# Routing logits of four feature blocks on four column groups, added up by a 128x16 matrix in the transposition

### What does this kernel compute?

```python
x = _layernorm(x + _L0_attn_ref(x, ...))        # linear attention, ends in O @ wo.T
# in _L0_ffn_ref, N = tokens, C = 2048 features, E = 16 experts
x = hidden_states.reshape(B * T, C)
logits = _l2norm(x, -1) @ _l2norm(sim_matrix, 0) - jax.nn.sigmoid(gates)
gated = jax.nn.relu(logits)
mask = _ste(gated)                              # or the best two, where no gate is open
masked_logits = jnp.where(mask > 0, gated, NEG_INF)
w = jax.nn.softmax(masked_logits, axis=-1) * (mask > 0)
q, k, v = (mix(q_proj), mix(k_proj), mix(v_proj))   # experts weighted with w
...
x = _layernorm(x + ffn(x))
```

### What was edited?

The sums `pS1` and `pS2` are made for each block as before. The logits of four blocks are made together behind the sums of the fourth: four f32 matmuls, each with 32 columns of `simn` (16 of the router and 16 of zero), write the partitions 0 to 31, 32 to 63, 64 to 95 and 96 to 127 of `pR`, so each goes to another column group of the array. `pR` then holds four partial logits of each expert. VectorE copies all 128 rows to `r128`. In place of transposing 48 rows with the identity, TensorE multiplies `r128` by `selg`, a 128x16 matrix with a one where the row modulo 32 is the column; this adds the four groups and puts tokens on partitions. The variance, which was copied into row 32 and transposed with the logits, is now transposed by four matmuls of its own from row 0 of `vb1`, and that copy is gone.

```diff
-                e.matmul(pR[:], simn[:, s, :], abuf[:, n % 20, :],
-                         start=(s == 0), stop=(s == 15)
                          ).then_inc(s_st, 1)
+                if s % 4 == 3:
+                    for g in range(4):
+                        mm = e.matmul(
+                            pR[32 * g:32 * g + 32, :],
+                            simn[:, s - 3 + g, :],
+                            abuf[:, (n - 3 + g) % 20, :],
+                            start=(s == 3), stop=(s == 15),
+                            skip_group_check=True)
+                    mm.then_inc(s_lg, 1)
...
                 for u in range(4):
-                    mm = e.transpose(pX[:, u, :],
-                                     r48[:, u * 128:(u + 1) * 128],
-                                     identf[0:48, 0:48])
+                    us = slice(u * 128, (u + 1) * 128)
+                    e.matmul(pX[:, u, 0:16], r128[:, us], selg[:],
+                             start=True, stop=True)
+                for u in range(4):
+                    us = slice(u * 128, (u + 1) * 128)
+                    mm = e.matmul(pX[:, u, 16:17], vb1[0:1, us],
+                                  onesf[0:1, :], start=True, stop=True)
                 mm.then_inc(s_tt, 1)
...
             def variance(p):
-                e.wait_ge(s_st, 16 * p + 16)
+                e.wait_ge(s_lg, 4 * p + 4)
...
-                e.tensor_copy(r48[0:16, :], pR[:]).then_inc(s_var, 1)
+                e.tensor_copy(r128[:], pR[:]).then_inc(s_var, 1)
                 e.wait_ge(s_mm1, 2 * p + 2)
                 e.scalar_tensor_tensor(vb1[:], pS2[:], 1.0 / D, musq1[:],
                                        ALU.mult,
                                        ALU.subtract).then_inc(s_var, 1)
-                e.wait_ge(s_var, 3 * p + 2)
-                e.tensor_copy(r48[32:33, :],
-                              vb1[32:33, :]).then_inc(s_var, 1)
```

More of the change, by code:

```diff
@@ L61, in build_program @@
     causal_h = nc.inline_tensor(causal_np, "c_causal").ap()
+    selg_np = np.zeros((128, E), dtype=np.float32)
+    for h in range(128):
+        if h % 32 < E:
+            selg_np[h, h % 32] = 1.0
+    selg_h = nc.inline_tensor(selg_np, "c_selg").ap()
     o1x128_h = nc.inline_tensor(np.ones((1, 128), dtype=np.float32),
@@ L109, in build_program @@
         osumf = at("osumf", [128, E])
-        simn = at("simn", [128, NCH, E])
+        simn = at("simn", [128, NCH, 32])
+        selg = at("selg", [128, E])
         simbc = at("simbc", [128, E])
@@ L161, in build_program @@
         rs1 = at("rs1", [128, 512])
-        r48 = at("r48", [48, 512])
+        r128 = at("r128", [128, 512])
         w3r = at("w3r", [80, 512], BF16)
@@ L215, in build_program @@
             pass
-        with nc.psum_tensor("pX", [128, 4, 48], F32) as pX:
+        with nc.psum_tensor("pX", [128, 4, 32], F32) as pX:
             pass
         with nc.psum_tensor("pXw", [16, 512], F32) as pXw, \
-                nc.psum_tensor("pR", [16, 512], F32) as pR, \
+                nc.psum_tensor("pR", [128, 512], F32) as pR, \
                 nc.psum_tensor("pW", [128, 4, 512], F32) as pW, \
@@ L251, in sp_setup @@
             for dst, src in [
-                    (simn[:, :, :],
+                    (selg[:], selg_h[:]),
+                    (simn[:, :, 0:16],
                      sim_h.rearrange("(a p) b -> p a b", p=128)),
@@ L263, in ve_setup @@
             e.memset(ones128[:], 1.0)
+            e.memset(simn[:, :, 16:32], 0.0)
             e.memset(onesf[:], 1.0).then_inc(s_p0v, 1)
-            e.wait_ge(s_const, 144)
-            e.tensor_tensor(simsq[:], simn[:], simn[:],
+            e.wait_ge(s_const, 160)
+            e.tensor_tensor(simsq[:], simn[:, :, 0:16], simn[:, :, 0:16],
                             ALU.mult).then_inc(s_p0v, 1)
@@ L281, in ve_setup @@
             e.tensor_tensor(
-                simn[:], simn[:],
+                simn[:, :, 0:16], simn[:, :, 0:16],
                 simbc[:].rearrange("p (o b) -> p o b", o=1)
@@ L316, in pe_setup @@
             for j in range(NCH):
-                mm = e.matmul(p0a[:], onesf[:], simn[:, j, :],
+                mm = e.matmul(p0a[:], onesf[:], simn[:, j, 0:16],
                               start=(j == 0), stop=(j == NCH - 1))
@@ L717, in build_program @@
         s_st = sem("stats_summed")
+        s_lg = sem("logits_of_four_blocks")
         s_mm1 = sem("mean_step")
@@ L734, in build_program @@
         s_pe = sem("experts_projected")
-        s_r48 = sem("logit_rows_zeroed")
         NVU = 27
@@ L857, in stats @@
                     e.wait_ge(s_mm1, 2 * (n // 16))
-                    e.wait_ge(s_var, 3 * (n // 16))
+                    e.wait_ge(s_var, 2 * (n // 16))
                 e.matmul(pS1[:], ones128[:], acp[:, n % 2, :],
@@ L861, in stats @@
                 e.matmul(pS2[:], ones128[:], asq1[:, n % 2, :],
-                         start=(s == 0), stop=(s == 15))
-                e.matmul(pR[:], simn[:, s, :], abuf[:, n % 20, :],
                          start=(s == 0), stop=(s == 15)
                          ).then_inc(s_st, 1)
+                if s % 4 == 3:
[7 more added lines that the diff above has]
+                    mm.then_inc(s_lg, 1)
             def ltrans(p):
-                e.wait_ge(s_var, 3 * p + 3)
+                e.wait_ge(s_var, 2 * p + 2)
                 if p > 0:
@@ L924, in mean @@
                     e.wait_ge(s_ln, 16 * p)
-                    e.wait_ge(s_var, 3 * p)
+                    e.wait_ge(s_var, 2 * p)
                 e.activation(mu1[:], pS1[:], AF.Copy,
@@ L1016, in tokens @@
                 e.wait_ge(s_tt, p + 1)
-                v0 = pX[:, :, 32:33].rearrange("p a o -> p (a o)")
+                v0 = pX[:, :, 16:17].rearrange("p a o -> p (a o)")
                 e.tensor_copy(rtk[:, 0, :], v0).then_inc(s_vu, 1)
@@ L1115, in ve_wo @@
             e.memset(w3r[:], 0.0)
-            e.memset(r48[:], 0.0).then_inc(s_r48, 1)
-            e.wait_ge(s_r48, 1)
             for c in range(8):
```

### Where does the old version spend its time?

How to read it: one execution, slowest core, us unless ns; L and a number is a source line. 1 busy time by engine, 2 the same in 40 slices (tenths; PEclk the granted TensorE clock), 3 DMA queues, 4 the chain that set the end, 5 groups by cost and what they waited for, 6 DMA issues and landing times.

```text
span 4807.9 us, 55404 instructions; the slowest of 8 cores (4792.9 to 4807.9 us)
## 1 busy us (share of the span) xinstructions
PE 4629.4 (96%) x21270; PEld 1999.7 (42%) x21270; DVE 1795.3 (37%) x2185; ACT 719.0 (15%) x1167; POOL 144.7 (3%) x220
## 2 busy tenths in 40 slices
PE   6999999999999999999999789999999998999997
PEld 2444444443344444333333234444444443444443
DVE  0000000022222222235444535454454566466555
ACT  0000000022222222222222000000000000222331
POOL 1000000000000000000000000000000000000001
PEclk9999999999999999999999889999999999999998
DMA  9732500051116111445555752151115110232223
GB/s 160 133 78 71 105 35 36 36 114 53 53 53 123 51 35 51 108 123 166 150 157 147 159 113 62 36 105 44 36 36 105 44 36 26 72 102 93 90 82 116
DMA packets 252211, 408.17 MB, mean 85 GB/s; under 512 B 13963, under 2 KB 145804, under 8 KB 246244
## 3 DMA queue, kind: packets, MB, share of 16 engines
q1 hardware_dynamic: 188596, 262.01, 17.5%
q0 software_dynamic: 63360, 142.62, 16.2%
HBM read 378.77 MB, written 118.10 MB: 103 GB/s over the span
## 4 chain that ended last, share of the span: by engine, by line
PE 92%; DVE 3%; DMA 2%; issue 1%; another core or an unknown queue 1%; ACT 0%; DVEq 0%; SPq 0%; POOL 0%; ACTq 0%; POOLq 0%
PE pE L1215 27%; PE pQU L585 19%; PE pP L452 18%; PE pO L1491 9%; PE pW L895 8%; PE pR L863 2%; DMA ar0a<-wkT 1%; PE pB L565 1%; PE pN L554 1%; DMA ybf<-ybf_s 1%; PE pS L1402 1%; PE pS L1434 1%; PE pS L1405 1%; PE pL L1421 1%
## 5 line engine op out<-in xcount | busy, mean ns | idle before, releaser
L1215 PE MATMUL pE<-arena,ybf 128*128 128x512 bf16 x4096 | 888.7, 379 | 3.5 <-DVE accf L1246 3.5
L1215 PEld LDWEIGHTS pE<-arena,ybf 128*128 128x128 bf16 x4096 | 400.4, 98 | 484.5 <-issue 6.2
L1491 PE MATMUL pO<-waoT,arena 128*128 128x512 bf16 x2048 | 532.2, 380 | 0.0
L1238 DVE TENSOR_TENSOR wstage<-pE,wrt 128x1024 bf16<-128x1024 f32 x192 | 235.2, 1225 | 641.0 <-PE pE L1215 640.9
L895 PE MATMUL pW<-ou,arena 128*128 128x512 bf16 x2048 | 464.6, 380 | 2.4 <-DVE osb L665 2.4
L520 DVE CAST vtmr<-pP 128x1024 bf16<-128x1024 f32 x64 | 78.4, 1225 | 875.7 <-PE pP L452 875.7
L1246 DVE TENSOR_REDUCE accf<-wstage 128x128 f32<-128x1024 bf16 x176 | 335.1, 1904 | 18.9 <-DVE wstage L1238 0.9
L895 PEld LDWEIGHTS pW<-ou,arena 128*128 128x128 bf16 x2048 | 190.7, 98 | 311.9 <-issue 99.9
L1620 ACT ACTIVATE pt<-pS 128x512 bf16<-128x512 f32 (+2 forms) x144 | 80.6, 559 | 1491.5 <-PE pS L1408 1424.7
L1491 PEld LDWEIGHTS pO<-waoT,arena 128*128 128x128 bf16 x2048 | 198.9, 98 | 232.5 <-issue 5.0
L1215 PE MATMUL pE<-ar1b,ybf 128*128 128x512 bf16 x1024 | 234.2, 390 | 44.4 <-DMA ybf<-ybf_s 40.9
(11 more groups left out here) (193 smaller groups left out, 3872.2 us busy)
## 6 DMA issues: line engine op xcount, KB each, us to landing
ybf<-ybf_s SPq DMA_DIRECT2D x56, 1024.0 KB, 6.4
xb<-xbf_s SPq DMA_DIRECT2D x24, 2048.0 KB, 10.2
xs<-x_fm SPq DMA_DIRECT2D x128, 256.0 KB, 3.2
y_s<-abuf SPq DMA_DIRECT2D x64, 512.0 KB, 4.4
ys<-y_s SPq DMA_DIRECT2D x128, 256.0 KB, 2.8
z_fm<-a POOLq DMA_DIRECT2D x64, 512.0 KB, 3.2
xb<-x_fm POOLq DMA_DIRECT2D x32, 512.0 KB, 14.7
xbf_s<-xb SPq DMA_DIRECT2D x8, 2048.0 KB, 8.2
```

The costliest lines, as they stand in the source:

```text
L1215: mm = e.matmul(pPE[x % 3][:, nn * 512:(nn + 1) * 512], ybf[i % 3][:, j, (g % 2) * 128:(g % 2 + 1) * 128], wpart(pi, hf, j, nn), start=(j ...
L1238: e.tensor_tensor(wstage[:, :, :], pPE[x % 3][:].rearrange("p (a b) -> p a b", a=8), wrt[:, g, 8 * hf:8 * hf + 8] .rearrange("p (a o) -> p ...
L1491: mm = e.matmul(pO2[:, n % 2, :], arena0[:, ei, k * 128:(k + 1) * 128], waoT(c)[:, ei, :], start=(ei == 0), stop=(ei == E - 1))
```

### How long did it take before?

| what | value |
|---|---|
| time, median of 3 runs (lowest, highest) | 4811.51 us (4810.19, 4812.95) |
| the profiled execution: its time, and its span on the slowest core | 4809.39 us, 4807.9 us |
| the eight cores' spans | 4792.9 to 4807.9 us |
| granted TensorE clock, all cores | 0.984 to 0.986 of full speed |
| TensorE busy, share of the span | 4629.4 us, 96% |
| VectorE, ScalarE busy | 37%, 15% |
| chain of waits: TensorE in all, of it `pW` L895 and `pR` L863 | 92%; 8%, 2% |
| `pW` matmuls, L895 | 2048 of 128x512 bf16, 464.6 us |
| first and last start of the `pR` matmuls, L863 | 2010.2 us, 2654.5 us |

### Did it help?

The kernel now needs 1.6% less time.

The change makes the kernel faster: the time goes from 4811.5 us (4810.19 to 4812.95) to 4735.0 us (4735.02 and 4735.03), a ratio of 0.9841, 95% interval 0.982 to 0.9862, or some 76 us. Of every kernel here some executions ran with one die or both at a lower granted clock; the times of the kernels here are those of the others.

What follows compares the result with a forecast made beforehand. The prediction took TensorE to bound the kernel where the change acts. It summed 48 us saved on logits, less 12 for the transposition and 8 for VectorE and stores, to 28 us faster: 4783 us, range 4742 to 4822.

Steps and rivals of the forecast that it cites:

- That TensorE sets the time where the change acts: Norm and routing stretch: TensorE is busy 38.80 of 40 us, so what it is spared is time, nearly one for one.
- That an f32 matmul's second pass holds back the next column group, so that eight passes take five pass times: Logits of four blocks: passes start in program order, about 2.4 us per set, 1.5 us saved 32 times, 48 us.
- full overlap: Logits of four blocks: all four column groups work at once, near 2.8 us saved per set, 90 us in all.
- The price of four blocks' logits, taken as 3.9 us: Logits before the change: a block's two passes hold TensorE for 0.97 us, so four serial blocks cost 3.9 us.
- The longer transposition, forecast at 12 us: Transposition in each chunk: sixteen passes in place of four, some 1.5 us more per chunk, 12 us for eight.
- What VectorE and denser stores take back, forecast at 8 us: Routing on VectorE has less slack behind a shorter block and stores come denser: another 8 us given back.
- The sum for full overlap, given as about 4745 us: Whole kernel: the time forecast if all four column groups overlap fully in the logits, about 4745 us.

### Why was the prediction wrong in size and right in direction?

The main cause of the outcome is that four f32 matmuls on four column groups of the array run side by side, their four first passes together and their four second passes together: 1.07 us for eight passes, against 3.62 us when the same four matmuls, issued at the same place, all go to one column group. With one group the kernel took 4791.7 us (mean of 4790.66 and 4792.83), with four 4735.0 us.

- **That TensorE sets the time where the change acts: right.** The stage became 73.8 us shorter and the span 74.4 us; the stages behind it moved up unchanged.
- **That an f32 matmul's second pass holds back the next column group, so that eight passes take five pass times: wrong, and this step made the miss.** The forecast took 48 us for it, named 90 us for full overlap as the less likely case, and came to 4783 us with a range down to 4742. Measured, the logits gave 101 us. Four passes start within about 0.03 us and the other four 0.45 us later. With two groups filled one behind the other eight passes took 1.92 us, four pass times, where program order would have made seven. So passes wait for those of their own column group only (if the loaded program lists the matmuls in the kernel's order, which no row shows). The Trainium skill ("TensorE: Matmul & The Clock Gate", Part 3, The mechanism) says that matmuls start in strict program order; for matmuls on different column groups the runs here show otherwise. The Trainium skill, in the same part of that page (Measured speedup vs the span model), gives 2.38 times for three column groups. That agrees in kind: here four gave 3.62 / 1.07 = 3.4 times.
- **The price of four blocks' logits, taken as 3.9 us: too low.** From block to block they cost 4 x 1.06 = 4.24 us, since the passes were counted from their own start to the next projection, and the step from the bf16 sums to them (0.30 us, where bf16 follows bf16 in 0.22 us) was left out. Issuing four blocks together, without overlap, brought that to 3.64 us, some 19 us in all; the overlap brought it from 3.64 to 1.08 us, 82 us.
- **The longer transposition, forecast at 12 us: right.** Its busy time rose from 3.5 to 16.2 us, 12.7 us, and it is on the path: with it doubled the stage took 23.4 us longer (the kernel 25 and 33 us), and TensorE's waits shrank by 1.5 us only.
- **What VectorE and denser stores take back, forecast at 8 us: right in kind, half the size.** TensorE's waits for ScalarE's bf16 copy rose by 9.4 us (17.9 to 27.3). In each of seven chunks it waits behind VectorE's routing, 2.2 to 3.7 us where it was 1.2 to 1.4 us before; late stores make some 2.6 us of these waits, an estimate from how late VectorE's adds started. The projections took 6.9 us longer (464.6 to 471.5), because four of those behind these waits and the first of the stage ran partly at 1.2 in place of 2.4 GHz (5.30 us at most in place of 3.62; the mean granted clock behind the longest wait was 0.60). The forecast had no term for the clock. With the routing alone moved behind the norm the kernel took 4710.4 us: 24.6 us less, which is more than the change had added, since the kernel before had such waits too.
- **The sum for full overlap, given as about 4745 us, is a slip:** 90 - 12 - 8 = 70 us less makes 4741.5 us. That this case comes so near to the measured 4735.0 us is partly luck, since the logits gave 11 us more than its 90 and the losses were 8 us more than its 20.

The terms add up, in us over the stage:

| term | us |
|---|---|
| logits, (4.24 - 1.08) x 32 | -101.1 |
| transposition, 16.2 - 3.5 | +12.7 |
| waits for the bf16 copy, 27.3 - 17.9 | +9.4 |
| projections, 471.5 - 464.6 | +6.9 |
| waits at the end of the stage, (1.8 + 8.4) - (2.9 + 8.7) | -1.4 |
| sum; measured | -73.5; -73.8 |

The terms compare the slowest cores of the two executions, core 1 before and core 7 after; they are partly busy times and partly steps between starts, so a sum that fits this closely is in part chance. On cores 0, 2, 4 and 6 the waits for the copy rose by 10 to 17 us. The clock's share differs by core: on core 3 the projections took 465.0 us after the change, as on core 1 before, although it had the same seven waits (2.24 to 3.98 us).

### What carries over to other kernels?

Where a matmul has few output columns and TensorE is the bound, collect several and give each its own column group, by the partitions its output starts at: the set then costs about what one costs (here, in f32, 1.08 us for four in place of 1.06 us for one), as long as their sums may be added up later for less. Price the adding and what the shorter period does to the engine that feeds it: here 29 of 101 us went back, and moving a 5.5 us routine on VectorE out of its fullest blocks returned 24.6 us. Look at the granted clock behind each new wait and behind each run of very small matmuls, since the next large matmuls can pay for both.

### What did the runs show that was not expected?

- With the transposition issued twice the granted clock fell behind 3.8 us in which TensorE was busy without a gap, with f32 passes of 1 and 16 columns: mean 0.60 in the stretch that followed, the next projection 5.31 us in place of 3.63, in each of seven chunks. So a stretch that the profile shows as busy can be followed by the lower clock.
- A pass of a 1x1 f32 matmul costs about as much as one with 16 columns: eight take 1.05 and 0.96 us, and the 64 of each kind in the stage 8.4 and 7.8 us. The variance, one row, costs as much to transpose as the logits.
- Issued together on one column group, an f32 set takes 3.64 us and not 4.25: before, each block's passes came 0.30 us behind the last sum, where a bf16 matmul comes 0.22 us behind it, and held TensorE for 0.97 us, where two passes in a row take 0.86 us (two of the 0.43 us that lie between starts). Three such steps less make the 0.6 us.
